# The opening loads of a mixed LoRA layer on two DMA queues, with the first projection split around a mix

## What was changed

x0 is loaded by ScalarE's queue, and the conditions by SyncE's, second after the mixing weights. Both halves of LoRA-A come ahead of x2. TensorE makes the high products of projection 0 before mix 2 and its low products after it; ScalarE and VectorE split LoRA-A before they split mix 1, and ScalarE splits the first base weight ahead of mix 2. The warm-up has 27 products instead of 32. VectorE's `second` (the second expert's gate) lies in unused columns of the projection's PSUM bank instead of SBUF.

```diff
-WARM_UP = 32
+WARM_UP = 27
...
+        HL_END = 512 - E
...
             sp.dma_start(mix_w[:], mix_weights).then_inc(mix_w_loaded, 16)
-            load_x(0)
+            sp.dma_start(cond[:], cond_row).then_inc(cond_loaded, 16)
             load_x(1)
-            load_x(2)
             load_hl(0)
             load_hl(1)
+            load_x(2)
             for k in range(TC):
                 sp.dma_start(base_w[:, k, :], base_v[:, k, :]).then_inc(base_w_loaded[k], 16)
...
         def _(act):
-            act.dma_start(cond[:], cond_row).then_inc(cond_loaded, 16)
+            act.dma_start(x_all[:, 0, :], x_g[0]).then_inc(x_loaded[0], 16)
...
             mixed_hi(0)
-            mixed_hi(1)
             hl_w_split(0)
             hl_w_split(1)
+            mixed_hi(1)
+            base_w_split(0)
             mixed_hi(2)
-            for k in range(TC - 1):
+            for k in range(1, TC - 1):
                 base_w_split(k)
...
-                nc.vector.tensor_scalar(second[:], expert[:], top_atf[:, 1:2], ratio[:], ALU.is_equal, ALU.mult
+                second = hl_ps[g % 2][:, HL_END:HL_END + E]
+                nc.vector.tensor_scalar(second, expert[:], top_atf[:, 1:2], ratio[:], ALU.is_equal, ALU.mult
                                         ).then_inc(second_ready, 1)
...
             mixed_lo(0)
-            mixed_lo(1)
             hl_w_split(0)
             hl_w_split(1)
+            mixed_lo(1)
             top_two(0)
...
-            def project(g):
+            def project_on_hi(g):
...
+
+            def project_on_lo(g):
+                hl, i = hl_ps[g % 2], g % Y_BUFS
                 for k in range(TC):
                     if g == 0 and k % 2 == 0:
                         pe.wait_ge(hl_w_lo_ready, k // 2 + 1)
...
+            def project(g):
+                project_on_hi(g)
+                project_on_lo(g)
...
             mix(0)
             mix(1)
+            project_on_hi(0)
             mix(2)
-            project(0)
+            project_on_lo(0)
             project(1)
```

More of the change, by code:

```diff
@@ L34, in mixed_lora_ffn @@
     HALF = D_OUT // 2
-    assert T % P == 0 and EK <= P and HL <= 512 and D_OUT <= 512 and TC == 4 and BATCHES == 4 and GROUPS > 4
+    assert T % P == 0 and EK <= P and HL + E <= 512 and D_OUT <= 512 and TC == 4 and BATCHES == 4 and GROUPS > 4
     x_g = x.rearrange("(g p) t -> g p t", p=P)
@@ L83, in mixed_lora_ffn @@
         norm = sb("norm", [P, 1])
-        second = sb("second", [P, E])
         gate = sb("gate", [P, E])
@@ L308, in gating @@
                 dve.wait_ge(second_ready, g + 1)
-                nc.vector.scalar_tensor_tensor(gate[:], expert[:], top_atf[:, 0:1], second[:],
+                nc.vector.scalar_tensor_tensor(gate[:], expert[:], top_atf[:, 0:1], second,
                                                ALU.is_equal, ALU.add).then_inc(gate_ready, 1)
```

## The computation

```python
W = weights[condition]                        # (64, 32, 32)
xf = einsum('bct,bcd->bdt', x, W).reshape(2048, 512)
base = xf @ base_W.T                          # 512 x 512
logits = xf @ gate_W.T                        # 28 experts
top_vals, top_idx = top_k(logits, 2)
top_probs = softmax(top_vals)                 # scattered into gate_full
h = einsum('nd,erd->ner', xf, lora_A)         # rank 8: 28 * 8 = 224 columns
h = h * (gate_full * 2)[:, :, None]
out = x + base + einsum('ner,eor->no', h, lora_B)
```

## The kernel as it stood

| | |
|---|---|
| median of 3 runs | 117.21 us (117.1 to 117.45) |
| the profiled execution | 117.05 us, span 115.3 us |
| busy, share of span | PE 96%, DVE 53%, ACT 23%, POOL 16% |
| chain of waits by engine | PE 96%, ACT 1% |
| waits of PE | 1.0 us for the zeros, 0.4 us for the high half of LoRA-A |
| DMA rate, second to sixth slice (2.9 us each, from 2.9 us) | 313, 340, 351, 299, 386 GB/s |
| issue to landing, median | mixing weights 1.9 us, x 8.2, LoRA-A 4.8, base weights 5.3, LoRA-B 7.8 |

### Its profile

How to read it: one execution, slowest core, us unless ns; L and a number is a source line. 1 busy time by engine, 2 the same in 40 slices (tenths; PEclk the granted TensorE clock), 3 DMA queues, 4 the chain that set the end, 5 groups by cost and what they waited for, 6 DMA issues and landing times.

```text
span 115.3 us, 2085 instructions
## 1 busy us (share of the span) xinstructions
PE 111.2 (96%) x690; PEld 98.9 (86%) x690; DVE 61.5 (53%) x202; ACT 27.0 (23%) x72; POOL 18.0 (16%) x72
## 2 busy tenths in 40 slices
PE   6989999999999999999999999999999999999990
PEld 6979888889898988989898888989898898988890
DVE  2167996726265382726547282644728264563651
ACT  4089143104021210402121030312113040211110
POOL 3706787002020200202020020200000000000000
DMA  2999999302020110202010020202002020200214
GB/s 67 313 340 351 299 386 385 139 0 94 0 97 0 40 51 0 91 0 97 3 63 28 0 91 0 96 4 86 5 0 91 0 95 2 91 0 0 91 38 144
DMA packets 6171, 10.60 MB, mean 92 GB/s; under 512 B 658, under 2 KB 1426, under 8 KB 6162
## 3 DMA queue, kind: packets, MB, share of 16 engines
q1 hardware_dynamic: 6160, 10.48, 26.2%
q10 hardware_dynamic: 2, 0.00, 0.0%
HBM read 6.28 MB, written 4.19 MB: 91 GB/s over the span
## 4 chain that ended last, share of the span: by engine, by line
PE 96%; ACT 1%; DVE 0%; issue 0%
PE out_ps L435 13%; PE out_ps L437 13%; PE out_ps L448 13%; PE yT_ps L405 12%; PE hl_ps L418 7%; PE out_ps L469 7%; PE hl_ps L422 6%; PE out_ps L471 6%; PE hl_ps L426 6%; PE out_ps L473 6%; PE gT_ps L479 3%; PE gT_ps L459 3%; ACT y_hi L226 1%; ACT hl_w_hi L248 1%; DVE result L337 0%
## 5 line engine op out<-in xcount | busy, mean ns | idle before, releaser
L435 PE MATMUL out_ps<-base_w_hi,y_hi 128*128 128x512 f32 (+1 forms) x68 | 25.6, 380 | 0.0
L437 PE MATMUL out_ps<-base_w_hi,y_lo 128*128 128x512 f32 (+1 forms) x68 | 25.5, 379 | 0.0
L330 DVE TENSOR_TENSOR result<-out_ps,x_all 128x512 f32<-128x512 f32 x15 | 10.4, 690 | 26.9 <-PE out_ps L473 26.8
L192 POOL COPY blocks<-mix_w 32x32 f32 x62 | 14.4, 233 | 51.0 <-PE yT_ps L405 46.5
L226 ACT CAST y_hi<-yT_ps 128x512 fp32r<-128x512 f32 x15 | 8.8, 588 | 55.0 <-PE yT_ps L405 55.0
L282 DVE TENSOR_TENSOR y_lo<-yT_ps,y_hi 128x512 fp32r<-128x512 f32 x15 | 10.4, 691 | 14.2 <-ACT y_hi L226 14.2
L448 PE MATMUL out_ps<-base_w_lo,y_hi 128*128 128x512 f32 (+1 forms) x68 | 17.4, 380 | 0.0
L405 PEld LDWEIGHTS yT_ps<-blocks,x_all 128*128 128x128 f32 x120 | 15.9, 195 | 1.1
L405 PE MATMUL yT_ps<-blocks,x_all 128*128 128x128 f32 x120 | 16.0, 278 | 0.0
L418 PE MATMUL hl_ps<-hl_w_hi,y_hi 128*128 128x252 f32 x64 | 14.1, 301 | 0.4 <-ACT hl_w_hi L248 0.4
L437 PEld LDWEIGHTS out_ps<-base_w_hi,y_lo 128*128 128x128 f32 x68 | 12.8, 188 | 2.0
(11 more groups left out here) (43 smaller groups left out, 102.7 us busy)
## 6 DMA issues: line engine op xcount, KB each, us to landing
x_all<-x SPq DMA_DIRECT2D x16, 256.0 KB, 8.2
out<-result SPq DMA_DIRECT2D x15, 256.0 KB, 2.0
base_w<-base_wT SPq DMA_DIRECT2D x4, 256.0 KB, 5.3
hl_w<-hl_wT SPq DMA_DIRECT2D x2, 252.0 KB, 4.8
lb<-lora_b SPq DMA_DIRECT2D x1, 448.0 KB, 7.8
out<-result SPq DMA_DIRECT2D x2, 128.0 KB, 1.7
mix_w<-mix_weights SPq DMA_DIRECT2D x1, 64.0 KB, 1.9
cond<-condition ACTq DMA_DIRECT2D x1, 0.2 KB
```

Source lines behind the costliest of these rows:

```text
L192: last = nc.gpsimd.tensor_copy(blocks[own, g % BLOCK_BUFS, own], mix_w[:, bass.ds(picks[b], 1), :].rearrange("p a d -> p (a d)"))
L435: nc.tensor.matmul(out_ps[bank][:, cols], y_hi[i][:, k, :], base_w_hi[:, k, cols], start=(k == 0), stop=False)
L437: nc.tensor.matmul(out_ps[bank][:, cols], y_lo[i][:, k, :], base_w_hi[:, k, cols], start=False, stop=False)
```

## On the chip

Slower: a run takes 1.1% more time than it did.

The changed kernel takes 118.70 us in the median of four runs (118.57 to 119.03), the kernel before on the same chip 117.31 us. The ratio is 1.0112, interval 1.0081 to 1.0144: slower by about 1.3 us.

A forecast was written before the change was run, and what follows sets the result against it. TensorE, busy 96% of the span, was taken to bound the kernel. Of 1.26 us lost before the first base product plus 0.56 us from the shorter warm-up, 0.6 us was expected back: 116.6 us, range 115.9 to 117.4.

The forecast's parts named there:

- Five fewer warm-up products allow mix 0 to start 0.56 us earlier: Kernel start on TensorE: warm-up products take 0.112 us each, so five fewer let mix 0 start 0.56 us earlier.
- the sum: Start to first base product: of 1.26 + 0.56 us not all comes back; first base product at 10.7 or 10.8 us.
- The strongest way to slower: Kernel start: conditions land after mixing weights, placement misses the warm-up, early products slow about a microsecond more: 117.9 us; slower 0.15.
- The first mixes may run slowly for longer: First mixes on TensorE: shorter warm-up may prolong their slow running, one reason not all 1.26 + 0.56 us come back.
- That makes LoRA-A's cast 0.7 us earlier: LoRA-A's load ahead of x2: its cast comes 0.7 us earlier, and eight high products fill time while x2 lands.
- The 0.75 us per 256 KB: Load of x2, now behind LoRA-A: 256 KB take some 0.75 us at the 340 GB/s of this stretch.
- off the path as was said: VectorE's second gate: moving it to PSUM shortens a step that is off the path; no size given.
- the 116.6 us forecast: Whole kernel: expected gain 0.6 us, to 116.6 us, range 115.9 to 117.4; chance of faster 0.62.

## Looking back

### Why the prediction was wrong

**The main cause.** The change lost 1.3 us (ratio 1.0112) because x0, moved to ScalarE's queue, is transferred at the same time as the two small loads that the first mix needs as well, and the conditions, which stand second on SyncE's queue, land too late. With x0 put back on SyncE's queue and all else left as changed, the kernel took 117.23 us against 117.39 (ratio 1.0009): some 1.2 of the 1.3 us are gone. The mixing weights take 2.7 us beside x0 and 1.8 us ahead of it, the conditions 2.88 us beside it and at most 1.4 ahead of it. x0 itself won about 0.1 us by the move (it lands at 4.04 instead of 4.18 us). The Trainium skill says in "DMA: Bandwidth & Descriptors", section "Issuing engines are not separate DMA queues", that loads of different engines run on the same 16 DMA engines and interleave, and that a second issuer saves only the time to issue. The runs here agree: 0.8 us earlier in issue came to about 0.1 us earlier in landing here, and to 0.6 with the conditions ahead of the mixing weights.

**"Five fewer warm-up products allow mix 0 to start 0.56 us earlier": the step that failed.** It took for granted that the block diagonal would be placed by 4.0 us, and the sum had no term for what x0 on a second queue does to the two small loads. The conditions landed at 4.06 us, their loads into registers (0.52 us on GpSimd, 0.57 on VectorE), hidden behind the mixing weights before, lay open behind them, and mix 0 started at 5.58 us instead of 4.59. That is 1.0 us later instead of 0.56 earlier.

**The strongest way to slower was the one that came, at 118.7 and not 117.9 us.** The prediction named the conditions on SyncE's queue, a missed warm-up and slow first products, and gave slower 0.15. It put the delay down to the second place in the queue, and that was half of it. At the same place, with x0 behind them on the same queue, the conditions were in time; first on the queue, with x0 still on the other, they were in time too (at most 1.3 us on the way, and 117.71 us against 117.39, ratio 1.0008). The delay took both. And the price was too low: the late start cost 1.0 us and the slow mixes another 1.26 (3.37 instead of 2.11 us), together 2.25. Of this 0.72 came back, since mixes that late no longer leave TensorE waiting for LoRA-A: from their end to the first base product it took 3.88 us instead of 4.60. That leaves 1.53 us, the 1.5 by which the profiled span grew. The mixes are read from one execution, but the four runs of the changed kernel lie within 0.5 us.

**"The first mixes may run slowly for longer" was right, and too small.** The prediction allowed for it as a part of the gain that would not come back, and in its way to slower at about a microsecond. TensorE idled for 1.5 us between warm-up and mix 0, and its products kept the slow level (1.2 GHz by their pace) until past 8.2 us, instead of about 5.0. With 42 warm-up products instead of 27 and nothing else changed, the kernel took 117.87 us against 117.20 (ratio 1.0047): filling the idle time gave back about 0.8 us while the data came as late as before.

**"That makes LoRA-A's cast 0.7 us earlier", and with it a gain: not seen.** With the new order alone, on the old queues and the old warm-up, the kernel took 117.32 us against 117.20 (ratio 0.9987, 0.9960 to 1.0014). The first half was cast 0.7 us earlier, but the second landed at 7.77 us, 5.2 us after its issue, and TensorE waited for each half in turn (0.4 us each), with mix 2, which had run ahead of that wait before, now behind it. The 0.75 us per 256 KB was worked out from a mean rate, and the landing of one load followed it only for the first half. In the full change this gain had no room anyway: with the old order and the changed queues (119.11 us, ratio 1.0139) there was no wait for LoRA-A either. The second gate in PSUM did shorten its VectorE step, from 353 to 308 ns in the mean (the longest of the 16 took 1160 ns before and 309 after), off the path as was said.

**What stays open.** Undoing the swap of the queues one way or another brought every version back to the time of before by its ratio (1.0008 to 1.0022), none to the 116.6 us forecast. Why the slow level lasted so differently from one version to the next is not known, so the slow mixes' part of the loss is measured but not explained. With x0 back on SyncE's queue mix 0 started at 4.23 us, earlier than before, but in the profiled execution the slow level lasted until about 7 us and the first base product came at 11.51 us instead of 11.30. Whether the shorter warm-up is what holds the slow level there was not tried by itself.

### What to carry to other kernels

When several loads must all be there before the first product, the one that lands last counts: send the small ones first and let the large one follow on the same queue, because a large load on a second queue takes its share from them and gains little itself (here 0.1 us, in one run 0.6). Before a load moves, list what is done with it after landing (here a register load of 0.5 us): work that was hidden behind another load comes open. A warm-up is cut only when the data are seen to arrive earlier, since after a gap the first products may run at half the pace (after 1.5 us here, 16 of them took 3.37 us instead of 2.11).

### What the runs showed of the hardware

- A 64 KB load took 1.8 to 1.9 us in the four kernels in which no large load was issued with it at the start, and 2.7 to 2.8 us in the four in which the 256 KB of x0 went out on the other queue at 0.74 us. x0 itself, issued on ScalarE's queue 0.1 us behind x1 on SyncE's, took 4.07 us; issued ahead of x1 on the one queue it took 2.64.
- The granted clock reads 1.00 in every stretch looked at, also where mix products ran at half the pace. In the first microseconds the level is to be read from the pace of equal products.
- The slow level ended at very different times: about 5.0 us in the kernel before, and near 7 us with 42 warm-up products, in both after work without a break since 0.99 us; only past 8.2 us after a break of 1.5 us; but near 5.9 us with the conditions ahead of x0, after a break of 1.35 us. After shorter breaks it ended later than that: near 7 us with x0 back on SyncE's queue (0.2 us), near 8.5 with the conditions ahead of the mixing weights (0.7) and near 10.5 with the queues and the warm-up changed alone (1.0). So the length of the break alone does not set it. The Trainium skill says in "TensorE: Matmul & The Clock Gate", Part 1 ("The HAM clock gate"), that the number of slow products differs from run to run of one kernel; no two executions of one kernel were compared here product by product.
